# Second norm of a fused expert and linear layer: variances from accumulated sums on two engines instead of bn_stats on VectorE

### Which function is being tuned?

```python
x = x + expert_layer(layernorm(x), token_ids, ctx, ctx, ctx)   # y = (silu(h Wg^T) * (h Wu^T)) Wd for the token's expert
x = x + einsum("bsi,oi->bso", layernorm(x), binarize(weight)) + bias
# layernorm(x) = (x - mean) / sqrt(var + 1e-5), over the 512 numbers of a row
# binarize(w)  = sign(w) * mean(|w|) of the output row
```

### What was edited?

For tiles 0 to 12 the residual sum is issued as a scalar_tensor_tensor whose accumulated output is the row sum (for an item of a tile's last expert, that of the finished row). ScalarE centres with it, writing sum - 512 x in place of mean - x, and a second ScalarE operation squares the centred rows with an accumulated output. GpSimd forms variance and power from that sum, with the factor 512 taken into the unit. VectorE takes no bn_stats and bn_aggr for these tiles. The squares go to a scratch area that nothing reads.

```diff
@@ -125,6 +125,8 @@
         xs = sb("xs", [P, NT * D])
         bn1, bn2 = sb("bn1", [P, NI, 6]), sb("bn2", [P, NT + 1, 6])
         mv1, mv2 = sb("mv1", [P, NI, 2]), sb("mv2", [P, NT, 2])
+        sum2, square_sum2 = sb("sum2", [P, NT]), sb("square_sum2", [P, NT])
+        squares = raw[:, 2, 0]
         var1, var2 = sb("var1", [P, NI]), sb("var2", [P, NT])
         rs1, rs2 = sb("rs1", [P, NI]), sb("rs2", [P, NT])
         rs1_in = sb("rs1_in", [P, NI])
@@ -150,6 +152,7 @@
         s_y, s_x1 = sem("s_y"), sem("s_x1")
 
         s_bn2, s_stats2 = sem("s_bn2"), sem("s_stats2")
+        s_square_sum2 = sem("s_square_sum2")
         s_var2, s_rs2 = sem("s_var2"), sem("s_rs2")
         s_h2 = sem("s_h2")
         s_h2T_ps, s_h2T_hi, s_h2T_lo = sem("s_h2T_ps"), sem("s_h2T_hi"), sem("s_h2T_lo")
@@ -303,7 +306,7 @@
 
             def power(j, mv, var, rs, s_stats, s_var, s_rs, unit=1.0):
 
-                pool.wait_ge(s_stats, j + 1)
+                pool.wait_ge(s_stats, j + 1 if s_stats is s_stats1 else j - BY_DMA + 1)
                 g.tensor_scalar(var[:, j:j + 1], mv[:, j, 1:2], EPS, unit ** -2, ALU.add, ALU.mult)\
                  .then_inc(s_var, 1)
                 pool.wait_ge(s_var, j + 1)
@@ -322,7 +325,16 @@
 
             def constants2(j):
 
-                power(j, mv2, var2, rs2, s_stats2, s_var2, s_rs2, UNIT)
+                if j < BY_DMA:
+
+                    unit = UNIT / D
+                    pool.wait_ge(s_square_sum2, j + 1)
+                    g.tensor_scalar(var2[:, j:j + 1], square_sum2[:, j:j + 1], 1.0 / D * unit ** -2, EPS * unit ** -2,
+                                    ALU.mult, ALU.add).then_inc(s_var2, 1)
+                    pool.wait_ge(s_var2, j + 1)
+                    g.tensor_tensor(rs2[:, j:j + 1], var2[:, j:j + 1], minus_half[:], ALU.pow).then_inc(s_rs2, 1)
+                else:
+                    power(j, mv2, var2, rs2, s_stats2, s_var2, s_rs2, UNIT)
 
             def add_bias(j):
 
@@ -443,7 +455,17 @@
                 a.activation(h2T_hi[:], ps_h2T[:], ACT.Copy).then_inc(s_h2T_hi, 1)
 
             def norm2(j):
-                act.wait_ge(s_stats2, j + 1)
+                if j < BY_DMA:
+
+                    act.wait_ge(s_x1, j + E)
+                    at_least(act, s_part_lo, j)
+                    a.activation(h2[:], tile_of(xs, j), ACT.Identity, bias=sum2[:, j:j + 1], scale=-float(D))\
+                     .then_inc(s_h2, 1)
+                    act.wait_ge(s_h2, j + 1)
+                    a.activation(squares, h2[:], ACT.Square, scale=1.0 / D, accum_out=square_sum2[:, j:j + 1])\
+                     .then_inc(s_square_sum2, 1)
+                    return
+                act.wait_ge(s_stats2, j - BY_DMA + 1)
                 if j <= BY_DMA:
                     at_least(act, s_part_lo, j)
                 else:
@@ -654,13 +676,14 @@
                 dve.wait_ge(s_h, min(j + E, NI))
                 at_least(dve, s_x1, j)
                 at_least(dve, s_y, j + 1)
-                v.tensor_tensor(tile_of(xs, tile), ps[:], tile_of(xs, tile), ALU.add).then_inc(s_x1, 1)
+                v.scalar_tensor_tensor(tile_of(xs, tile), ps[:], 1.0, tile_of(xs, tile), ALU.mult, ALU.add,
+                                       accum_out=sum2[:, bass.ds(tile, 1)]).then_inc(s_x1, 1)
 
             def stats2(j):
 
                 dve.wait_ge(s_x1, j + E)
                 v.bn_stats(bn2[:, j], tile_of(xs, j)).then_inc(s_bn2, 1)
-                dve.wait_ge(s_bn2, j + 1)
+                dve.wait_ge(s_bn2, j - BY_DMA + 1)
                 v.bn_aggr(mv2[:, j], bn2[:, j]).then_inc(s_stats2, 1)
 
             def make_part1_lo(j):
@@ -741,7 +764,7 @@
                     stats1(i + 3, next_tile)
                 if has(i - 1, NI):
                     residual(i - 1, prev_tile)
-                if has(i - LAG + 1, NT):
+                if i - LAG + 1 >= BY_DMA:
                     stats2(i - LAG + 1)
                 if has(i, NI):
                     rest(gT_lo, ps_gT, gT_hi, s_gT_hi, s_gT_lo, i)
@@ -791,7 +814,7 @@
                 v.tensor_tensor(x_half, ps[:, cols], x_half, ALU.add).then_inc(s_x1, 1)
                 dve.wait_ge(s_x1, NI + n)
                 v.bn_stats(bn2[:, LAST_TILE + n], xs[:, LAST_TILE * D:][:, cols]).then_inc(s_bn2, 1)
-            dve.wait_ge(s_bn2, NT + 1)
+            dve.wait_ge(s_bn2, NT - BY_DMA + 1)
             v.bn_aggr(mv2[:, LAST_TILE], bn2[:, LAST_TILE:]).then_inc(s_stats2, 1)
             rest(gT_lo, ps_h2T, gT_hi, s_h2T_hi, s_h2T_lo, 1)
             add_bias(LAST_TILE)
```

### What did one profiled run look like?

How to read it: one execution, slowest core, us unless ns; L and a number is a source line. 1 busy time by engine, 2 the same in 40 slices (tenths; PEclk the granted TensorE clock), 3 DMA queues, 4 the chain that set the end, 5 groups by cost and what they waited for, 6 DMA issues and landing times.

```text
span 174.5 us, 2906 instructions
## 1 busy us (share of the span) xinstructions
PE 160.7 (92%) x767; PEld 115.9 (66%) x767; DVE 132.3 (76%) x266; ACT 89.0 (51%) x147; POOL 106.6 (61%) x156
## 2 busy tenths in 40 slices
PE   4998999989997899999979999999999999999940
PEld 1435787768885577685748586867768686878730
DVE  3989887994869696969696786969678887438780
ACT  5464696746373737190828365482756636322400
POOL 4176677882061656466676867677686874727682
PEclk9999999999999999999999999999999999999997
DMA  3949999842006361617061734436173435600113
GB/s 106 376 128 283 355 397 392 257 127 58 0 2 134 70 129 52 121 41 160 21 131 63 173 60 122 89 95 121 68 171 60 124 69 111 122 0 4 60 60 120
DMA packets 33102, 21.95 MB, mean 126 GB/s; under 512 B 27712, under 2 KB 27712, under 8 KB 33088
## 3 DMA queue, kind: packets, MB, share of 16 engines
q1 hardware_dynamic: 30528, 13.38, 31.7%
q0 software_dynamic: 2560, 8.39, 14.4%
HBM read 11.02 MB, written 4.20 MB: 87 GB/s over the span
## 4 chain that ended last, share of the span: by engine, by line
PE 50%; DVE 17%; DMA 10%; issue 7%; ACT 6%; DVEq 2%; POOL 2%; SPq 2%; POOLq 1%; ACTq 0%
PE ps_y L855 12%; PE ps_z L855 11%; PE ps_m L926 8%; DMA raw<-raw 7%; PE ps_z L862 5%; PE ps_y L862 5%; PE ps_gT L836 3%; DVE bn L643 2%; DMA xs<-in_x,token_of 2%; DVEq L226 2%; DVE xs L657 2%; ACT silu L409 2%; DVE raw L669 2%; DVE bn L662 2%; SPq L262 2%
## 5 line engine op out<-in xcount | busy, mean ns | idle before, releaser
L341 POOL TENSOR_TENSOR out_rows<-xs,scaled 128x512 f32<-128x512 f32 x15 | 22.4, 1493 | 18.0 <-issue 15.2
L451 ACT ACTIVATE h<-xs,mv 128x512 f32<-128x512 f32 x16 | 11.6, 723 | 33.3 <-DVE mv L664 33.0
L926 PE MATMUL ps_m<-raw 128*128 128x512 f16 x104 | 24.7, 380 | 2.9 <-DMA raw<-raw 2.9
L307 POOL TENSOR_SCALAR var<-mv 128x1 f32<-128x1 f32 x35 | 7.4, 212 | 27.6 <-DVE mv L664 23.7
L855 PE MATMUL ps_y<-ct_hi,gT_hi 128*128 x72 | 22.2, 431 | 0.8 <-DVE xs L657 0.7
L299 POOL DMA_INDIRECT xs<-in_x,token_of x16 | 16.9, 1058 | 9.3 <-DVE token_of L595 5.3
L310 POOL TENSOR_TENSOR rs<-var,minus_half 128x1 f32<-128x1 f32 x35 | 20.1, 574 | 2.9
L855 PE MATMUL ps_z<-ct_hi,hT_hi 128*128 x72 | 21.2, 415 | 0.3 <-ACT hT_hi L426 0.3
L926 PEld LDWEIGHTS ps_m<-raw 128*128 128x128 f16 x104 | 9.2, 98 | 16.1 <-issue 4.3
L862 PE MATMUL ps_y<-ct_hi,gT_lo 128*128 x72 | 19.9, 397 | 0.0
L855 PE MATMUL ps_z<-ct_lo,hT_hi 128*128 x72 | 19.9, 395 | 0.0
(11 more groups left out here) (163 smaller groups left out, 302.3 us busy)
## 6 DMA issues: line engine op xcount, KB each, us to landing
raw<-in_ctx_t SPq DMA_DIRECT2D x4, 1024.0 KB, 7.5
w_raw<-in_weight SPq DMA_DIRECT2D x1, 1024.0 KB, 12.8
wt_raw<-in_weight_t SPq DMA_DIRECT2D x1, 1024.0 KB, 15.9
raw<-raw SPq DMA_TRANSPOSE x25, 3.1
xs<-in_x,token_of POOLq DMA_INDIRECT x16, 4.8
bias_bc<-in_bias SPq DMA_DIRECT2D x1, 256.0 KB, 16.9
alpha<-alpha_dram SPq DMA_DIRECT2D x1, 256.0 KB, 5.0
out_rows_dram<-out_rows,token_of POOLq DMA_INDIRECT x15, 3.0
```

The lines of the kernel that those rows point to most:

```text
L341: g.tensor_tensor(out_rows[half][:], tile_of(xs, j), scaled[:], ALU.add).then_inc(s_out, 1)
L451: a.activation(h2[:], tile_of(xs, j), ACT.Identity, bias=mv2[:, j, 0:1], scale=-1.0).then_inc(s_h2, 1)
L926: last = t.matmul(ps_m[:], block, half_sign16[:, k], start=(part == 0 and k == 0), stop=(part == 1 and k == KD - 1))
```

### How fast was the old version?

| | |
|---|---|
| profiled execution | 176.31 us, span 174.5 us, granted TensorE clock 0.993 |
| PE busy | 160.7 us (92%) |
| DVE (VectorE) busy | 132.3 us (76%) |
| POOL (GpSimd) busy | 106.6 us (61%) |
| ACT (ScalarE) busy | 89.0 us (51%) |
| chain that ended last, by engine | PE 50%, DVE 17%, DMA 10%, issue 7%, ACT 6% |
| TensorE's waits for the transposed parts (`ps_m <- raw`) | 2.9 us, 3 times |
| ScalarE's waits before the second norm's centring | 33.0 us for DVE `mv` |

### Did it help?

New time over old: 1.0443, so slower.

The changed kernel takes 184.59 us (median, 184.31 to 185.1) against 176.52 us of the kernel before beside it: ratio 1.0443, 95% interval 1.0402 to 1.0485. It is slower by some 8 us, well outside the predicted range.

What follows compares the result with a forecast made beforehand. The VectorE-ScalarE loop was taken as the bound to about 98 us, then TensorE. Four stages at +0.2 us give +0.8 us, the TensorE stretch another 0 to 1 us: 177.4 us predicted, range 176.1 to 179.0.

Steps and rivals of the forecast that it cites:

- The loop as the bound up to 98 us: Residual to next residual through VectorE and ScalarE: 7.55 us a turn bounds the kernel until TensorE's 7.76 us stages take over.
- The count of four: Stages before 98 us where the loop binds: four, together costing +0.8 us.
- Silu and gate 0.1 us later: On ScalarE behind the residual: residual, centring, squares and accumulator read take about 2.4 us before silu, against 2.30 before.
- the way to a gain: Accumulating read and handovers overlap, silu starts up to 0.2 us earlier, about 175.6 us; faster by over 0.5% given 0.13.
- Second norm's high part 0.5 us later on ScalarE: GpSimd's power waits for the squares, so this part starts near 3.4 us behind the residual instead of 2.87.
- Everything behind that moves by 0.5 us: ScalarE's work after the second norm's high part shifts by 0.5 us; the loop becomes 7.75 us, +0.2.
- The low part of the first norm 0.2 us later: On VectorE, at 5.95 us behind the residual, it waits for its high part until about 6.15.
- The saving itself: VectorE without bn_stats and bn_aggr in thirteen stages: 0.9 us saved each, turning into a wait for silu.

### Why was the prediction wrong?

The main cause of the loss: GpSimd's program has the first norm's power behind the second norm's, and the change makes the second norm's start 0.58 us later. In the kernel before the first norm's power ended only 0.09 us ahead of its user, so the delay went into the loop between VectorE and ScalarE, and grew there: the first norm's variance took 0.52 us instead of 0.19 beside a VectorE operation, and VectorE's low part of the first norm, now begun behind GpSimd's sum of finished rows, took 1.35 us instead of 0.74. The turn of the loop rose from 7.55 to 8.78 us. With the changed arithmetic kept and only the first norm's variance and power issued ahead of the second norm's, the kernel took 176.6 us against 175.46 us for the kernel before, instead of 184.59 against 176.52 us. With the old arithmetic kept and one more power of 0.57 us put ahead of the second norm's, it took 186.27 us, again against 175.46 us.

- *The loop as the bound up to 98 us, for four stages of 7.55 us, only 0.2 us shorter than TensorE's 7.76 us.* Right in what bound the kernel there and in how close the two are, which is why a longer turn costs so much: above 7.76 us TensorE waits for it. After, the loop bound the kernel until about 147 us, and seven turns cost 8.24 us more. The count of four was misread: the two turns from the gate at 66.06 to that at 84.86 took 9.48 and 9.32 us, and only from there on is a turn some 7.55 us (7.53 to 7.57, one of 7.90). The change left these two at 9.39 and 9.45 us. In each of them the kernel before already had a slow VectorE operation beside GpSimd's sum: a low part of 1.64 us at 69.37 us, and at 79.15 us two sign operations on the weights in 1.85 us, against 0.75 us for two after the change, when the sum had ended.
- *Silu and gate 0.1 us later, or, as the way to a gain, up to 0.2 us earlier.* The second happened, without the gain: they came 0.18 and 0.17 us earlier behind the residual (2.12 for 2.30, 2.83 for 3.00). The residual with an accumulated output took 0.69 us, as the plain one did, with a read of 0.08 us, not 0.75; and silu began 0.63 us behind the squares (93.55 - 92.92), as the accumulator read starts before the squares end. It gave nothing back, because the low part further on in the same turn then waited 0.64 us for its high part.
- *Second norm's high part 0.5 us later on ScalarE.* The mechanism was right: it moved from 2.87 to 3.23 us behind the residual. With the first norm's power issued ahead of the second norm's, this path is what is left, and the turn of 7.92 us is 0.37 above the old one where 0.2 was forecast; but that order itself makes the second norm's power later, and its high part came at 3.53 us.
- *Everything behind that moves by 0.5 us, so that the turn becomes 7.75 us.* This is the step that failed. It followed GpSimd only as far as the second norm's power. Behind it in GpSimd's order stand the 1.29 us bias sum and the first norm's variance and power, and these set the first norm's high part: 5.79 us behind the residual, 0.95 later than the old 4.84, instead of the 5.3 that a shift of 0.5 gives. The turn became 8.78 us.
- *The low part of the first norm 0.2 us later, at its old length.* The second miss, which follows from the first. Late by 0.60 us, it no longer began ahead of GpSimd's sum of 512 columns but behind it, and took 1.35 us instead of 0.74; the forecast had no term for that. With that sum cut to one column it took 0.75 us again, the turn fell to 8.19 us and the time to 179.62 us. The collision is thus 0.59 us of the 1.23 us that the turn grew.

The rows show both orders of the low part and GpSimd's sum. With VectorE first, they took 0.74 and 1.68 us; with GpSimd first, the sum took 1.31 us and the low part 1.35 us. This agrees with the Trainium skill, SBUF — State Buffer, section "Who interferes with whom": a VectorE instruction with both inputs in SBUF and a GpSimd instruction that reads SBUF exclude each other, and the one that starts later waits. The lengthening here is somewhat less than the time by which the second begins before the first ends: 0.61 us of 0.80 for the low part, some 0.38 of 0.52 for the sum.

By differences of turns, the growth of 1.23 us is 0.59 for the collision (8.78 us in the changed kernel, 8.19 with GpSimd's sum cut to one column), 0.27 for the rest of the first norm's late power (8.19 to 7.92, with that power issued ahead of the second norm's), and 0.37 that stays with this order (7.92 to the old 7.55). This split is approximate, since each was measured by a kernel of its own. With the order changed GpSimd again starts the second norm's variance late: the squares' sum is read by 99.43 us, the variance starts at 99.84, behind a power that ends at 99.76 and a store's issue of 1.07 us ahead of that. Whether another order would take this back was not tried. The saving itself came much as forecast: VectorE's 0.9 us a stage turned for the most part into a longer wait for silu, 1.52 us instead of 0.79.

### What carries over to other kernels?

When a result comes later on one engine, follow it through the whole program of the engine that waits for it, and not only to its own users: what stands behind the wait in the same order is late too, and in this tight loop one more operation of 0.57 us on 128 numbers, issued once a stage for thirteen tiles, cost 10.8 us. Before work is moved off a busy engine, look for operations elsewhere that end just as their user starts; here it was a group with 0.09 us to spare, about the length of a handover, on an engine busy for 61% of the span. And where a VectorE operation with two operands in SBUF meets a GpSimd operation that reads SBUF, as the low part met the sum here, the one that started second took longer (1.35 us for 0.74, 1.68 for 1.30), so a small shift can turn a harmless overlap into a cost on the critical path.

### What did the runs show that was not expected?

- An accumulated output was nearly free on VectorE: the residual sum took 0.69 us with it as without, plus a read of 0.08 us beside which the next operation already ran. On ScalarE the read of 0.19 us overlapped the squares, so that the pass with its read held up the next operation by 0.63 us.
- GpSimd's variance of 128x1 elements took 0.52 us instead of 0.19 where it started beside a VectorE low part (95.93 us, the low part from 95.60 for 0.80 us); it added 0.33 us to the chain of the first norm's power.
